# Gated mixing split between two engines, norms ahead of gates, and another order of the row tiles

## Chip, cores and metric

The kernel runs on the 8 cores of one Trainium2 chip. Each core takes two of the 16 graphs, and no core waits for another. The metric is the device time in microseconds of the slowest core, the median of several runs.

## What is computed

Four graph layers, each followed by a residual and a layer norm, over 16 graphs of 1024 nodes with 256 features. Layers 0 and 2 are gated: with the degree norm n of a node (layer 0 takes the absolute values of the adjacency),

```python
f_hom = einsum('bnm,bmd->bnd', adj, (x @ theta) * norm) * norm
f_het = x @ W_h
gate = sigmoid(x @ W_t + b_t)
out = elu(gate * f_hom + (1 - gate) * f_het)
x = layernorm(x + out)
```

Layer 1 multiplies three times by the row-normalised adjacency and sums the terms with four taps; layer 3 is one product with the adjacency and a bias. All is float32.

## The kernel before

Every core keeps both of its transposed adjacencies (4 MB each) in SBUF and goes through eight steps, `STEPS`: layer 0 of graph 0, layer 0 of graph 1, layer 1 of graph 0, and so on. Steps 0, 1, 4 and 5 are gated, 2 and 3 are the chain of layer 1, 6 and 7 the last layer. Each of the five engines has an instruction stream of its own, written out by hand in that order, and engines wait for each other only through counting semaphores (`signal("dve_last", ...)` and so on): the order of the lines in an engine's block is the order of its queue.

A step has two parts. In the first, TensorE multiplies each of eight row tiles of x (128 nodes) by the weights (`through_weights`, L458 for theta and W_h together, L472 for the gate's logits). To keep float32 accuracy a matrix is held as a high and a low part, so f = x theta becomes `f_hi` (ScalarE, L682) and `f_lo` (VectorE, L828). ScalarE copies f_het into `side` (L708), VectorE adds the bias to the logits (L821) and ScalarE takes their tanh (L643). In the second part TensorE multiplies adjacency blocks by f (`product`, L525), the first two or three output tiles together, the others one by one; between the output tiles 3 to 6 it transposes the next step's x (`turn`, L415), which ScalarE and VectorE split into `xt_hi` and `xt_lo` (L585, L813).

For a gated step the mixing runs in pairs of row tiles u. GpSimd turns tanh into the gate (`gates`, L1022: 0.5 tanh + 0.5). VectorE reads a finished product from PSUM and forms product times norm minus side (`read_last`, L869). GpSimd multiplies by the gate (L1029) and adds side (L1032) in `mix`. ScalarE takes relu and exp for the elu (`exponential`, L648, L650). VectorE forms the residual and its statistics (`residual`, L894, L898, L912 to L917), GpSimd the inverse deviation (L1039 to L1045), ScalarE the normalised x (`normalise`, L657). VectorE does `residual` for pairs 0 and 1 inside the step, behind output tiles 3 and 5; those of pairs 2 and 3 stand in the next step.

The product banks in PSUM are shared: in a gated step's first part TensorE waits for the read of the step before's last product (`dve_last`) ahead of the second tile's logits (L470) or of the third x bank (L453).

Steps 0 and 1 also inspect the adjacency while it is loaded. Row tiles of 128 x 1024 come through five staging buffers, issued by SP (L363), each when VectorE and ScalarE are done with the tile five places earlier (L354). VectorE tests a tile for values that a short float can't hold (`mask`, L774, L780), ScalarE sums its absolute values (`degrees`, L596). GpSimd makes the norm of a pair of tiles from two such sums (`find_norms`, L1003, L1006); f of a tile needs its norm. `LOOKS` says in front of which output tile each row tile is handled, alike for both engines: the key is (step, in the products or not, output tile). GpSimd also issues the loads of the transposed adjacency (L987, L995).

## Time and profile before

| | |
|---|---|
| median of 3 runs | 329.71 us (329.18 to 329.77) |
| the profiled execution's own time | 329.78 us |
| its span, on its slowest core (core 5) | 328.0 us |
| spans of the eight cores | 325.1 to 328.0 us |
| busy: PE, VectorE, GpSimd, ScalarE | 301.7, 218.7, 156.6, 153.3 us |

In the profile PE is TensorE's matmul queue, PEld its weight loads, DVE VectorE, ACT ScalarE, POOL GpSimd, SP the engine that issues most loads. "L869" is a line of the kernel. A row of a timeline has the start in us from the span's start, the duration, the engine, the operation, its output and inputs, and in brackets the time that the engine stood idle before it and what ended that.

### The profile page before, as it was taken

What the parts mean: (1) busy time and instruction counts of PE and PEld (TensorE: products, weight loads), DVE (VectorE), ACT (ScalarE), POOL (GpSimd) and SP (SyncE); (2) the same over time, 40 slices, a digit from 0 to 9 for tenths busy, and PEclk for the clock granted to TensorE, in tenths of its full rate; (3) what the DMA queues carried; (4) which work ended last, traced back from release to release, by engine and by line L of the source; (5) the groups of instructions that cost most, each with busy time, mean ns of one, the idle gap of its engine ahead of it and who ended that gap; (6) DMA issues with size and microseconds to landing.
All of it is one profiled execution on the core that took longest, in us unless ns stands there. A gap on an engine that the chain in (4) does not pass through costs nothing.

```text
span 328.0 us, 6049 instructions; the slowest of 8 cores (325.1 to 328.0 us)
## 1 busy us (share of the span) xinstructions
PE 301.7 (92%) x2244; PEld 287.3 (88%) x2244; DVE 218.7 (67%) x465; ACT 153.3 (47%) x335; POOL 156.6 (48%) x246
## 2 busy tenths in 40 slices
PE   2699897899969999999999999999999998999992
PEld 1588796789969999999999999889988997999991
DVE  0678379877997765458764438673798559967452
ACT  2677369493554353114432202473458426443522
POOL 0248289864979800005850001353673366974632
PEclk9999999599997999999999999999999999999997
DMA  7999999961000000000000000000000000000131
GB/s 191 273 334 313 270 341 314 311 214 55 3 0 1 2 2 0 2 0 2 1 2 0 2 0 2 1 3 0 2 0 3 0 2 0 1 2 1 66 130 68
DMA packets 6848, 23.89 MB, mean 73 GB/s; under 512 B 672, under 2 KB 1056, under 8 KB 6560
## 3 DMA queue, kind: packets, MB, share of 16 engines
q1 hardware_dynamic: 4608, 15.08, 14.4%
q0 software_dynamic: 2208, 8.39, 8.7%
q8 instruction: 20, 0.33, 0.4%
q14 instruction: 12, 0.10, 0.1%
HBM read 21.37 MB, written 2.10 MB: 72 GB/s over the span
## 4 chain that ended last, share of the span: by engine, by line
PE 60%; DVE 16%; POOL 10%; issue 5%; DMA 4%; ACT 3%; SPq 2%; POOLq 0%; DVEq 0%
PE product_ps L525 40%; PE x_ps L458 7%; DMA stage_adj<-in_adj_rows 4%; DVE y L898 4%; PE product_ps L458 4%; PE product_ps L472 3%; DVE y L894 3%; PE logit_ps L472 2%; POOL side L1063 2%; PE turn_ps L415 2%; DVE mixed L869 1%; POOL side L1067 1%; POOL rstd L1043 1%; DVE xt_lo L813 1%; DVE stats L912 1%
## 5 line engine op out<-in xcount | busy, mean ns | idle before, releaser
L525 PE MATMUL product_ps<-f_hi,adj 128*128 128x256 f32 x768 | 189.6, 287 | 2.7 <-DVE gate L821 1.2
L525 PE MATMUL product_ps<-f_lo,adj 128*128 128x256 f32 x768 | 186.1, 283 | 0.0
L525 PEld LDWEIGHTS product_ps<-f_hi,adj 128*128 128x128 f32 x768 | 147.0, 191 | 4.7 <-DVE gate L821 1.6
L525 PEld LDWEIGHTS product_ps<-f_lo,adj 128*128 128x128 f32 x768 | 147.2, 192 | 0.0
L1039 POOL TENSOR_SCALAR rstd<-mean_var 128x2 f32<-128x2 f32 x32 | 7.7, 239 | 111.7 <-DVE mean_var L917 111.1
L657 ACT ACTIVATE x<-y,shift,rstd 128x256 f32<-128x256 f32 x63 | 34.2, 596 | 31.6 <-POOL shift L1045 31.6
L585 ACT ACTIVATE xt_hi<-turn_ps 128x512 fp32r<-128x512 f32 x32 | 18.9, 596 | 61.1 <-PE turn_ps L415 61.1
L828 DVE SCALAR_TENSOR_TENSOR f_lo<-product_ps,norms,f_hi 128x256 fp32r<-128x256 f32 x40 | 19.2, 479 | 27.5 <-ACT f_hi L741 25.8
L458 PE MATMUL x_ps<-w_hi,xt_hi 128*128 128x512 f32 (+1 forms) x80 | 30.0, 375 | 3.9 <-DVE w_lo L923 3.8
L741 ACT ACTIVATE f_hi<-product_ps,norms 128x256 fp32r<-128x256 f32 x32 | 14.5, 473 | 34.6 <-PE product_ps L525 34.6
L813 DVE TENSOR_TENSOR xt_lo<-turn_ps,xt_hi 128x512 fp32r<-128x512 f32 x32 | 21.8, 684 | 12.3 <-ACT xt_hi L585 12.3
L458 PE MATMUL x_ps<-w_lo,xt_hi 128*128 128x512 f32 (+1 forms) x80 | 29.5, 369 | 0.0
L458 PE MATMUL x_ps<-w_hi,xt_lo 128*128 128x512 f32 (+1 forms) x80 | 29.1, 363 | 0.0
L842 DVE SCALAR_TENSOR_TENSOR side<-product_ps,norms,side 128x256 f32<-128x256 f32 x48 | 22.6, 474 | 9.7 <-PE product_ps L525 9.7
L1029 POOL TENSOR_TENSOR mixed<-mixed,gate 128x512 f32<-128x512 f32 x16 | 22.0, 1373 | 11.9 <-DVE mixed L869 11.9
L869 DVE SCALAR_TENSOR_TENSOR mixed<-product_ps,norms,side 128x256 f32<-128x256 f32 x32 | 14.6, 472 | 16.2 <-PE product_ps L525 16.2
L415 PE MATMUL turn_ps<-identity,x 128*128 128x128 f32 x128 | 19.8, 282 | 5.9 <-DMA x<-in_x 5.2
L1032 POOL TENSOR_TENSOR mixed<-mixed,side 128x512 f32<-128x512 f32 x16 | 24.5, 1530 | 1.3
L1043 POOL TENSOR_TENSOR rstd<-rstd,minus_half 128x2 f32<-128x2 f32 x32 | 23.2, 725 | 2.7
L898 DVE SCALAR_TENSOR_TENSOR y<-expo,y 128x512 f32<-128x512 f32 x16 | 21.8, 1365 | 0.5
L458 PEld LDWEIGHTS x_ps<-w_hi,xt_hi 128*128 128x128 f32 x80 | 16.3, 204 | 5.7 <-issue 4.2
L415 PEld LDWEIGHTS turn_ps<-identity,x 128*128 128x128 f32 x128 | 15.4, 146 | 6.1 <-issue 6.1
(93 smaller groups left out, 526.7 us busy)
## 6 DMA issues: line engine op xcount, KB each, us to landing
stage_adj<-in_adj_rows SPq DMA_DIRECT2D x16, 512.0 KB, 10.6
adj<-in_adj_t POOLq DMA_DIRECT2D x8, 512.0 KB, 10.0
adj<-in_adj_t POOLq DMA_DIRECT2D x2, 2048.0 KB, 15.0
x<-in_x SPq DMA_DIRECT2D x4, 512.0 KB, 7.6
stage_adj<-in_weights SPq DMA_DIRECT2D x1, 1024.0 KB, 5.8
out<-x SPq DMA_DIRECT2D x1, 1024.0 KB, 4.2
out<-x SPq DMA_DIRECT2D x3, 256.0 KB, 2.3
gate<-in_weights SPq DMA_DIRECT2D x1, 512.0 KB, 7.7
```

Source lines behind the costliest of these rows:

```text
L415: last = nc.tensor.transpose(turn_ps[u % 2][:, k, t * P:(t + 1) * P], xs[s][:, 2 * u + t, k * P:(k + 1) * P], identity[:, :])
L458: last = nc.tensor.matmul(x_bank(step, t)[:, 0:width * D], x_part[:, k, tile], w_part[:, k, first:first + width, :], start=n == 0, stop=n ...
L525: last = nc.tensor.matmul(product_bank(step, stage, t), block, f, start=(m == 0 and part is f_hi), stop=(m == T - 1 and part is f_lo))
L585: nc.scalar.activation(xt_hi[:, :, 2 * u * P:(2 * u + 2) * P], turn_ps[u % 2][:, :, :], ACT.Copy).then_inc(act_xt_hi.sem, 1)
L657: last = nc.scalar.activation(xs[step.slot][:, t, :], y_buffer(step, u)[:, t % 2, :], ACT.Identity, scale=rstd[:, t:t + 1], bias=shift[:, ...
L813: nc.vector.tensor_tensor(xt_lo[:, :, at], turn_ps[u % 2][:, :, :], xt_hi[:, :, at].bitcast(F32), ALU.subtract).then_inc(dve_xt.sem, 1)
L828: nc.vector.scalar_tensor_tensor(f_lo[:, b, t, :], source, scale, f_hi[:, b, t, :].bitcast(F32), ALU.mult, ALU.subtract).then_inc(dve_f.se ...
L842: nc.vector.scalar_tensor_tensor(side[:, t, :], source, norms[:, s, CONV + stage + 1, t:t + 1], side[:, t, :], ALU.mult, ALU.add).then_inc ...
L898: nc.vector.scalar_tensor_tensor(to, expo[:, u % 2], -1.0, to, ALU.add, ALU.add).then_inc(dve_y.sem, 1)
L1029: nc.gpsimd.tensor_tensor(mixed[:, u % 2], mixed[:, u % 2], pair(gate, u), ALU.mult).then_inc(pool_mul.sem, 1)
L1032: nc.gpsimd.tensor_tensor(mixed[:, u % 2], mixed[:, u % 2], pair(side, u), ALU.add).then_inc(pool_mix.sem, 1)
L1043: nc.gpsimd.tensor_tensor(at, at, minus_half[:, 0:2], ALU.pow).then_inc(pool_rstd.sem, 1)
```

## The change

`LOOKS` of the first graph: no row tile is handled in front of output tile 1 any more; tiles 2 and 3 come in front of output tile 2, tiles 4 and 5 in front of 3.

The mixing gate * h + (1 - gate) * side is split in another way. GpSimd's `gates` now makes 0.5 - 0.5 tanh, which is 1 - gate, multiplies side by it, and then turns it into the gate as 1 - (1 - gate): three operations per pair, ahead of the products. VectorE's `read_last` forms product * norm * gate and, with every second tile, adds side for the pair. `mix` is gone from GpSimd, and whatever waited for it waits for VectorE's `dve_mix`.

In GpSimd's order the gates of steps 0 and 1 stand behind all norms of the step (behind the loop over the pairs), and in step 1 also behind a weight split (L1111) and ahead of the inverse deviations of step 0's pairs 2 and 3. In steps 4 and 5 they stay inside the loop.

```diff
@@ -68,7 +68,7 @@
 
 LATE_SPLIT = 2
 
-LOOKS = ({(0, False, 0): [0, 1], (0, False, 1): [2, 3], (0, False, 2): [4], (0, False, 3): [5], (0, False, 4): [6],
+LOOKS = ({(0, False, 0): [0, 1], (0, False, 2): [2, 3], (0, False, 3): [4, 5], (0, False, 4): [6],
           (0, False, 5): [7]},
          {(0, True, 5): [0], (0, True, 6): [1], (0, True, 7): [2], (1, False, 0): [3], (1, False, 1): [4],
           (1, False, 2): [5], (1, False, 3): [6], (1, False, 4): [7]})
@@ -257,6 +257,7 @@
         dve_logit = signal("dve_logit", gated(T))
         dve_f = signal("dve_f", f_counts)
         dve_link = signal("dve_link", {CHAIN: 2 * T})
+        dve_mix = signal("dve_mix", gated(PAIRS))
         dve_last = signal("dve_last", every(T))
         dve_act = signal("dve_act", {0: PAIRS, 1: PAIRS, 2: PAIRS})
         dve_y = signal("dve_y", {0: PAIRS, 1: PAIRS, 2: PAIRS})
@@ -267,8 +268,8 @@
         pool_norm = signal("pool_norm", {0: PAIRS})
         pool_plain_shifted = signal("pool_plain_shifted", {CHAIN: 1})
         pool_gate = signal("pool_gate", gated(PAIRS))
-        pool_mul = signal("pool_mul", gated(PAIRS))
-        pool_mix = signal("pool_mix", gated(PAIRS))
+        pool_rest = signal("pool_rest", gated(PAIRS))
+        pool_kept = signal("pool_kept", gated(PAIRS))
         pool_h = signal("pool_h", {CHAIN: PAIRS})
         pool_side = signal("pool_side", {CHAIN: PAIRS, LAST: PAIRS})
         pool_var = signal("pool_var", every(PAIRS))
@@ -644,7 +645,7 @@
 
 
             def exponential(step, u):
-                act.wait_ge(pool_mix.sem, pool_mix.at(step, u + 1))
+                act.wait_ge(dve_mix.sem, dve_mix.at(step, u + 1))
                 nc.scalar.activation(expo[:, u % 2], mixed[:, u % 2], ACT.Relu, scale=-1.0).then_inc(act_relu.sem, 1)
                 act.wait_ge(act_relu.sem, act_relu.at(step, u + 1))
                 nc.scalar.activation(expo[:, u % 2], expo[:, u % 2], ACT.Exp, scale=-1.0).then_inc(act_exp.sem, 1)
@@ -666,7 +667,7 @@
             def side_free(step, t):
                 before = step.before()
                 if before.gated:
-                    act.wait_ge(pool_mix.sem, pool_mix.at(before, t // 2 + 1))
+                    act.wait_ge(dve_mix.sem, dve_mix.at(before, t // 2 + 1))
                 elif before.layer == CHAIN:
                     act.wait_ge(dve_act.sem, dve_act.at(before, t // 2 + 1))
                 else:
@@ -817,7 +818,7 @@
                 dve.wait_ge(pe_logit.sem, pe_logit.at(step, t + 1))
                 if t % 2 == 0 and step.gated_before():
 
-                    dve.wait_ge(pool_mix.sem, pool_mix.at(step.gated_before(), t // 2 + 1))
+                    dve.wait_ge(dve_mix.sem, dve_mix.at(step.gated_before(), t // 2 + 1))
                 nc.vector.tensor_tensor(gate[:, t, :], logit_bank(step, t), gate_bias[:, GATED.index(step.layer), :],
                                         ALU.add).then_inc(dve_logit.sem, 1)
 
@@ -866,8 +867,14 @@
                     nc.vector.tensor_tensor(y_buffer(step, u)[:, t % 2, :], source, side[:, t, :],
                                             ALU.add).then_inc(dve_last.sem, 1)
                     return
+                if t % 2 == 0:
+                    dve.wait_ge(pool_gate.sem, pool_gate.at(step, u + 1))
                 nc.vector.scalar_tensor_tensor(mixed[:, u % 2, t % 2, :], source, norm_of(step, t),
-                                               side[:, t, :], ALU.mult, ALU.subtract).then_inc(dve_last.sem, 1)
+                                               gate[:, t, :], ALU.mult, ALU.mult).then_inc(dve_last.sem, 1)
+                if t % 2 == 1:
+                    dve.wait_ge(dve_last.sem, dve_last.at(step, t + 1))
+                    nc.vector.tensor_tensor(mixed[:, u % 2], mixed[:, u % 2], pair(side, u),
+                                            ALU.add).then_inc(dve_mix.sem, 1)
 
 
             def statistics_free(step, u):
@@ -890,7 +897,7 @@
                     y_free(step, u)
                 if step.gated:
 
-                    dve.wait_ge(pool_mix.sem, pool_mix.at(step, u + 1))
+                    dve.wait_ge(dve_mix.sem, dve_mix.at(step, u + 1))
                     nc.vector.scalar_tensor_tensor(to, mixed[:, u % 2], 0.0, x_pair, ALU.max,
                                                    ALU.add).then_inc(dve_act.sem, 1)
                     dve.wait_ge(dve_act.sem, dve_act.at(step, u + 1))
@@ -1019,17 +1026,13 @@
             def gates(step, u):
                 pool.wait_ge(act_gate.sem, act_gate.at(step, 2 * u + 2))
                 pool.sem_inc(waits_apart, 1)
-                nc.gpsimd.tensor_scalar(pair(gate, u), pair(gate, u), 0.5, 0.5, ALU.mult,
+                nc.gpsimd.tensor_scalar(pair(gate, u), pair(gate, u), -0.5, 0.5, ALU.mult,
+                                        ALU.add).then_inc(pool_rest.sem, 1)
+                pool.wait_ge(pool_rest.sem, pool_rest.at(step, u + 1))
+                nc.gpsimd.tensor_tensor(pair(side, u), pair(side, u), pair(gate, u), ALU.mult).then_inc(pool_kept.sem, 1)
+                pool.wait_ge(pool_kept.sem, pool_kept.at(step, u + 1))
+                nc.gpsimd.tensor_scalar(pair(gate, u), pair(gate, u), -1.0, 1.0, ALU.mult,
                                         ALU.add).then_inc(pool_gate.sem, 1)
-
-
-            def mix(step, u):
-                pool.wait_ge(dve_last.sem, dve_last.at(step, 2 * u + 2))
-                pool.wait_ge(pool_gate.sem, pool_gate.at(step, u + 1))
-                nc.gpsimd.tensor_tensor(mixed[:, u % 2], mixed[:, u % 2], pair(gate, u),
-                                        ALU.mult).then_inc(pool_mul.sem, 1)
-                pool.wait_ge(pool_mul.sem, pool_mul.at(step, u + 1))
-                nc.gpsimd.tensor_tensor(mixed[:, u % 2], mixed[:, u % 2], pair(side, u), ALU.add).then_inc(pool_mix.sem, 1)
 
 
             def inverse_deviation(step, u):
@@ -1049,7 +1052,7 @@
             def side_free(step, u):
                 before = step.before()
                 if before.gated:
-                    pool.wait_ge(pool_mix.sem, pool_mix.at(before, u + 1))
+                    pool.wait_ge(dve_mix.sem, dve_mix.at(before, u + 1))
                 elif before.layer == CHAIN:
                     pool.wait_ge(dve_act.sem, dve_act.at(before, u + 1))
                 else:
@@ -1091,8 +1094,6 @@
                 if step.place == 0:
                     for m in FIRST_LOADS[0]:
                         load_adj(0, m)
-                if before is not None and before.gated:
-                    mix(before, PAIRS - 1)
                 if before is not None and step.gated and step.layer:
                     inverse_deviation(before, 2)
                 for u in range(PAIRS):
@@ -1111,27 +1112,24 @@
                         nc.gpsimd.tensor_tensor(w_lo[:, :, PLACE[FIRST], :], weight_f32(FIRST),
                                                 w_hi[:, :, PLACE[FIRST], :].bitcast(F32),
                                                 ALU.subtract).then_inc(second_lo_made, 1)
-                    if step.gated:
+                    if step.gated and step.layer:
                         gates(step, u)
-                    elif u in (1, 3) and before.layer != LAST:
+                    elif not step.gated and u in (1, 3) and before.layer != LAST:
                         inverse_deviation(before, 2 + u // 2)
                     if before is not None and step.gated and step.layer and u == 0:
                         inverse_deviation(before, 3)
+                if step.layer == 0:
+                    for u in range(PAIRS):
+                        gates(step, u)
                 if step.place == 1:
                     inverse_deviation(before, 2)
-                if step.gated:
-                    mix(step, 0)
                 if step.place == 0:
                     load_second(0)
                 if step.place == 1:
                     inverse_deviation(before, 3)
-                if step.gated:
-                    mix(step, 1)
                 if step.place == 0:
                     load_second(1)
                 inverse_deviation(step, 0)
-                if step.gated:
-                    mix(step, 2)
                 if step.place == 0:
                     find_norms(STEPS[1], 0)
                     load_second(2)
```

## Rows read from the trace of the kernel before

**Rows 1.** the page, busy us, share of the span and instructions of each engine

```profile
PE 301.7 (92%) x2244; PEld 287.3 (88%) x2244; DVE 218.7 (67%) x465; ACT 153.3 (47%) x335; POOL 156.6 (48%) x246
```

**Rows 2.** timeline of PE, core 5: where it stood idle between start and end

```profile
34.14 0.39 PE L525 MATMUL product_ps<-f_hi,adj 128*128 128x256 f32 x1 [1.15 <-DVE gate L821]
...
58.30 0.58 PE L472 MATMUL product_ps<-w_hi,xt_hi 128*128 128x256 f32 x1 [3.17 <-DVE mixed L869]
...
97.81 0.39 PE L458 MATMUL product_ps<-w_hi,xt_hi 128*128 128x256 f32 x1 [2.05 <-DVE mixed L869]
...
278.73 0.38 PE L458 MATMUL product_ps<-w_hi,xt_hi 128*128 128x256 f32 x1 [1.62 <-DVE mixed L869]
...
284.95 0.39 PE L525 MATMUL product_ps<-f_hi,adj 128*128 128x256 f32 x1 [0.45 <-DVE f_lo L828]
```

**Rows 3.** timeline of DVE, the tail of step 0

```profile
43.36 0.69 DVE L813 TENSOR_TENSOR xt_lo<-turn_ps,xt_hi 128x512 fp32r<-128x512 f32 x1 [0.58 <-ACT xt_hi L585]
...
44.99 1.68 DVE L898 SCALAR_TENSOR_TENSOR y<-expo,y 128x512 f32<-128x512 f32 x1
...
50.32 1.41 DVE L894 SCALAR_TENSOR_TENSOR y<-mixed,x 128x512 f32<-128x512 f32 x1
51.76 1.67 DVE L898 SCALAR_TENSOR_TENSOR y<-expo,y 128x512 f32<-128x512 f32 x1
...
57.77 0.48 DVE L869 SCALAR_TENSOR_TENSOR mixed<-product_ps,norms,side 128x256 f32<-128x256 f32 x1
```

**Rows 4.** single lines: duration min/median/max in ns, first and last start

```profile
L894 DVE SCALAR_TENSOR_TENSOR y<-mixed,x x16: 680/1005/1770, 44.0 to 285.8; 128x512 f32<-128x512 f32 x16
...
L898 DVE SCALAR_TENSOR_TENSOR y<-expo,y x16: 691/1662/1812, 45.0 to 286.5; 128x512 f32<-128x512 f32 x16
...
L905 DVE TENSOR_TENSOR y<-y,x x8: 691/692/1146, 144.8 to 216.4; 128x512 f32<-128x512 f32 x8
...
L1022 POOL TENSOR_SCALAR gate<-gate x16: 616/619/1635, 25.7 to 259.7; 128x512 f32<-128x512 f32 x16
...
L1029 POOL TENSOR_TENSOR mixed<-mixed,gate x16: 1287/1294/2193, 40.5 to 279.1; 128x512 f32<-128x512 f32 x16
```

**Rows 5.** timeline of POOL, the tail of step 0

```profile
49.88 1.30 POOL L1029 TENSOR_TENSOR mixed<-mixed,gate 128x512 f32<-128x512 f32 x1 [0.16 <-DVE mixed L869]
51.26 1.62 POOL L1032 TENSOR_TENSOR mixed<-mixed,side 128x512 f32<-128x512 f32 x1
```

**Rows 6.** timeline of ACT, core 5, first part of step 1

```profile
62.77 0.64 ACT L648 ACTIVATE expo<-mixed 128x512 f32<-128x512 f32 x1 [2.61 <-POOL mixed L1032]
...
68.90 1.07 ACT L596 ACTIVATE f_hi<-stage_adj 128x1024 fp32r<-128x1024 f32 x1
```

**Rows 7.** windows: length, busy PE PEld DVE ACT POOL, then PE clock, DMA share, GB/s

```profile
62.00:64.00 2.00, 2.00 (x9) 1.82 (x8) 2.00 (x3) 1.20 (x3) 1.83 (x3) 0.50 1.17 338
...
68.00:70.00 2.00, 2.00 (x14) 1.74 (x13) 1.26 (x2) 2.00 (x7) 0.89 (x2) 1.00 0.29 103
```

**Rows 8.** timeline of ACT, core 3, the last row tile

```profile
68.71 1.06 ACT L596 ACTIVATE f_hi<-stage_adj 128x1024 fp32r<-128x1024 f32 x1 [0.24 <-DMA stage_adj<-in_adj_rows]
```

**Rows 9.** timeline of SP, core 5, the issue of the last row tile

```profile
57.95 0.33 SPq L363 DMA_DIRECT2D stage_adj<-in_adj_rows  x1
```

**Rows 10.** timeline of POOL, core 5, steps 0 and 1

```profile
30.00 1.63 POOL L1022 TENSOR_SCALAR gate<-gate 128x512 f32<-128x512 f32 x1 [1.01 <-ACT gate L643]
...
72.88 1.30 POOL L1111 TENSOR_TENSOR w_lo<-y,w_hi 128x512 fp32r<-128x512 f32 x1
```

**Rows 11.** the page's groups: xcount, busy us, mean ns of one, idle before

```profile
L657 ACT ACTIVATE x<-y,shift,rstd 128x256 f32<-128x256 f32 x63 | 34.2, 596 | 31.6 <-POOL shift L1045 31.6
...
L1043 POOL TENSOR_TENSOR rstd<-rstd,minus_half 128x2 f32<-128x2 f32 x32 | 23.2, 725 | 2.7
```

**Rows 12.** timeline of DVE, core 5, the products of step 1

```profile
85.64 0.68 DVE L813 TENSOR_TENSOR xt_lo<-turn_ps,xt_hi 128x512 fp32r<-128x512 f32 x1
...
91.83 1.69 DVE L894 SCALAR_TENSOR_TENSOR y<-mixed,x 128x512 f32<-128x512 f32 x1
```

## The prediction

> **What bounds the kernel now.** The first line of the page shows a TensorE-bound kernel: PE is busy for 92% of 328.0 us [rows 1]. So an edit that adds or removes no matmul can win only what PE idles, or loses at the lower clock. The second view is PE's timeline, kept to rows with an idle time in brackets. Much of its idle time lies at the very start, ahead of anything touched here, and at the end, after PE's last product. In between the reader is to see five stalls [rows 2]: 1.15 before the first products of step 0, 3.17 where step 1's logits need the last read of step 0's products, 2.05 at the same seam of steps 1 and 2, 1.62 at that of steps 5 and 6, and 0.45 after it. Four of them name VectorE; that is all this change can reach.
>
> Why is VectorE late? Its timeline in step 0's tail shows work without a gap from 43.36 to 58.25, the end of L869 for row tile 7 [rows 3], while PE stands from 55.13. Three operations of that stretch (L898, L894, L898) take 1.68, 1.41 and 1.67; the same lines have minima of 0.69 and 0.68 [rows 4]. The POOL timeline tells why: the multiply L1029 runs to 51.18 and L894 ends 0.55 later; the add L1032 runs to 52.88 and L898 ends 0.55 later [rows 3, 5]. A VectorE operation with two SBUF inputs does its work only when POOL's operation is over; L869, which reads PSUM, keeps its 0.45 to 0.48.
>
> Last comes ACT's timeline after the seam. The exponential of step 0's last pair waits 2.61 for POOL's mix [rows 6], and ACT works through from there to PE's next products. So in step 1 not PE is the pacer but ACT, and PE's lower clock (0.50, which is 1.2 GHz, in 62 to 64, after the 3.17 us in which PE did nothing) [rows 7] is partly hidden.
>
> **The change, part by part.** I keep core 5's old times.
>
> *Mix moved.* Each gated pair loses L1029 and L1032 on POOL (1.29 and more each) and gets, on POOL and earlier, a second pass over the gate (0.62, as L1022) and a multiply of side (1.29, as L1029) [rows 4]. On VectorE L869 only swaps an operand; one add of 128x512 is new, 0.69 like L905 [rows 4], 16 in all, 11 us of a 67% busy engine [rows 1]. The bounds of one add are 0.69 and 1.15, L905's extremes.
>
> *Step 0's tail.* Gone from VectorE: 0.99 + 0.73 + 0.98 = 2.7, since POOL has no mix left there. New ahead of L869 of tile 7: two adds, 1.4, of which 0.58 fall in the wait for xt_hi at 43.36 [rows 3]. Net 1.9; the 3.17 us become about 1.3. The add of the last pair comes after L869 and is not on PE's wait.
>
> *Step 1's start.* The exponential no longer waits for POOL, which alone would bring ACT forward by 2.6, with VectorE's earlier logits by up to 3.5. Against that stand the row tiles of the second graph. On core 3 ACT waits 0.24 for the last one, which lands at 68.71 [rows 8]; on core 5 it is issued at 57.95 [rows 9], once VectorE has masked the tile whose buffer it takes. That mask moves by the 1.9 of the tail, and so does the landing if the DMA needs as long as now. I take 1.9. Below: the DMA share falls from 1.17 to 0.29 only after 68 [rows 7], so all may land no sooner: 0.3. Above: 3.5.
>
> *Norms first, row tiles moved.* In step 0 a gate operation of 1.63 stands before the last norm [rows 10]; without it that norm, f and the logits that PE awaits come sooner, by at most the 1.15 of [rows 2]. But row tiles 2 and 3 are now handled after f of tile 1 and its turns, so the norm behind them comes about 1.4 later (an estimate: two turns of 0.6 [rows 11] and smaller work now stand ahead of them on ACT), with the seven adj loads queued on POOL after it, and the last row load on SP waits for tile 2's buffer. The DMA is full anyway. I take +0.5, between -1.4 and +1.15. In step 0 the four gates then stand on POOL beside products; the first is needed only when three tiles' products end together, so nobody waits.
>
> *Step 1's products.* All gates of step 1 now stand behind L1111 (1.30) [rows 10], and ahead of the inverse deviations of step 0's last two pairs, which normalise, ACT's next turn and VectorE wait for in that order. Last degree: 68.90 - 1.9, 1.07 [rows 6] and some 0.2 for its accumulator; norms 1.0, most of it one operation like L1043 [rows 11]; L1111 1.3: the gates start at 70.55. A pair costs 0.62 + 1.29 + 0.62 and three handovers of 0.08 as between the two of [rows 5], 2.8; four give 11.2, plus an estimated 1.3 for meetings with VectorE: 83.05. Inverse deviation 1.6 (four small operations, the longest 0.73), two normalisations 1.1, a turn of about the same size 0.6 [rows 11]: ACT hands over at 86.35. VectorE's turn stood at 85.64 [rows 12], 83.74 with the 1.9: 2.6 later. After it three blocked operations, each some 1.7 as at 91.83 [rows 12], shrink by 1.0 and one add costs 0.7: 2.3 back. Sum -0.3, between -2 and +1. The seam's stall stays near its 2.05.
>
> That VectorE and POOL block each other is the row reading of [rows 3, 5]. The Trainium skill (page "SBUF — State Buffer", section "Who interferes with whom") makes it a rule: a VectorE instruction with two SBUF inputs and a GpSimd one that reads SBUF exclude each other for the whole instruction, and the first to start wins. This speaks against the change too, as the gates now run beside step 1's residuals: six operations, each waiting for half of a 1.29, put VectorE's turn 4.3 later and the sum at 2.2, which is 327.6.
>
> *Layer 2 (steps 4, 5).* The gates stay interleaved, 2.2 longer per pair, ahead of one inverse deviation. POOL is half idle [rows 1] and ACT meets this a few tenths later, under matmuls; if that cover went, step 4's product would start up to 2.2 later. In step 5's tail the relief is by the medians 2 x (1.66 - 0.69) + 2 x (1.0 - 0.68) = 2.6 [rows 4], less 0.8 for adds: 1.8 for the 1.62 and part of the 0.45 [rows 2]. I take 1.8 (0.5 to 2.07). The seam of steps 4 and 5 hardly stalls now: 0.
>
> **Sum:** 0.5 + 1.9 - 0.3 + 1.8 = 3.9 us off the profiled execution's own 329.8 (span 328.0, 1.8 around it): **325.9 us**. The median of the runs is 329.7, so nothing is to be added.
>
> **Rivals.**
> *Fuller gain.* Rows land in time on every core and ACT runs through: 1.15 + 3.5 + 0 + 2.07 = 6.7, **323.1**. For it: ACT shows no DMA wait on core 5 [rows 6]. Against: core 3 [rows 8], and the slowest core counts.
> *Rows no sooner.* Step 1 gives 0.3 instead of 1.9: 2.3, **327.5**. For it: the DMA share [rows 7]. Against: the load's issue hangs on VectorE's mask.
> *Slower: POOL's queue in step 1.* The four gates become the bound. The other terms give 4.2; they are eaten when VectorE's turn comes at 83.74 + 2.3 + 4.2 = 90.24, hence when the gates end at 86.9, or 4.1 us a pair. The price taken is 2.8 (3.1 with meetings). For it: L1022 has taken 1.63 and L1029 2.19 [rows 4]; at 1.63 + 2.19 + 1.63 and handovers a pair costs 5.65, the gates end at 93.15, 6.2 past the point: **336**. Against: such lengths came beside masks, which are over by then.
> *No relief.* If the long L894 and L898 have another cause than POOL, the adds push every tail by 0.8 and step 1's by 2: about 4 lost against 3 won from the removed wait, **331**. Against: [rows 3, 5], twice to the hundredth.
>
> **How the numbers follow.** About 0.2% (0.66 us) can be told from no change. Chances: forecast 0.5; fuller gain 0.17; rows no sooner 0.18; POOL's queue 0.11; no relief 0.04. Nearly all of the first three are faster; 0.02 of the forecast and 0.02 of the third end within 0.2%, with 0.02 of POOL's queue: faster 0.81, same 0.06, slower 0.13. The range reaches from 322.0, the bounds of the fuller gain apart, to 329.0, which leaves out the slower cases and little more.
>
> **What would show it.** Right: L894 and L898 near 0.69 in the tails of steps 0, 4 and 5; step 1's first stall near 1.3; no ACT wait at the exponential; the 1.62 gone. Wrong: ACT waiting on the last row tile until 68.7; POOL's four gates in step 1 ending after 87 and ACT's normalise waiting on them; a longer stall at the seam of steps 1 and 2. L1029's multiply slower than 2 us in its new place would break the forecast.

## The result, and the profile after

The changed kernel takes **326.9 us** (median of 7 runs, 326.5 to 328.9); the kernel before, run beside it, 329.7. The ratio is 0.992, with a 95% interval of 0.989 to 0.995: faster, by 2.8 us on the medians, under one per cent. The ratios leave out the few executions in which one die ran at a lower clock and took 3 to 7% longer. The profiled execution took 326.74 us with a span of 324.9 on core 7; the other cores' spans go down to 321.7.

First the page of the changed kernel: busy us, share of the span and instructions of each engine, to be laid beside [rows 1].

```profile
PE 298.6 (92%) x2244; PEld 283.9 (87%) x2244; DVE 219.4 (68%) x481; ACT 152.9 (47%) x335; POOL 143.3 (44%) x246
```

VectorE got its 16 adds and is busy hardly longer (218.7 before), because it no longer spends time inside operations that POOL holds up. POOL lost 13.3 us. PE lost 3.1 us of busy time with the same 2244 matmuls; one reason is that the stretches at the lower clock behind the first two seams are no longer there (last section).

The timeline of PE, core 7, the rows that stood idle; they answer to [rows 2].

```profile
26.91 0.39 PE L473 MATMUL product_ps<-w_hi,xt_hi 128*128 128x256 f32 x1 [1.08 <-DVE gate L822]
...
36.19 0.35 PE L526 MATMUL product_ps<-f_hi,adj 128*128 128x256 f32 x1 [0.52 <-DMA adj<-in_adj_t]
37.44 0.36 PE L526 MATMUL product_ps<-f_hi,adj 128*128 128x256 f32 x1 [0.30 <-DMA adj<-in_adj_t]
38.70 0.35 PE L526 MATMUL product_ps<-f_hi,adj 128*128 128x256 f32 x1 [0.31 <-DMA adj<-in_adj_t]
39.94 0.35 PE L526 MATMUL product_ps<-f_hi,adj 128*128 128x256 f32 x1 [0.30 <-DMA adj<-in_adj_t]
57.44 0.38 PE L473 MATMUL product_ps<-w_hi,xt_hi 128*128 128x256 f32 x1 [1.36 <-DVE mixed L872]
66.78 0.39 PE L473 MATMUL product_ps<-w_hi,xt_hi 128*128 128x256 f32 x1 [0.59 <-DVE gate L822]
70.26 0.39 PE L473 MATMUL logit_ps<-w_hi,xt_hi 128*128 128x256 f32 x1 [1.01 <-DVE gate L822]
...
85.97 0.39 PE L526 MATMUL product_ps<-f_hi,adj 128*128 128x256 f32 x1 [0.78 <-DVE mixed L872]
88.97 0.63 PE L416 MATMUL turn_ps<-identity,x 128*128 128x128 f32 x4 [0.83 <-DVE xt_lo L814]
92.45 0.63 PE L416 MATMUL turn_ps<-identity,x 128*128 128x128 f32 x4 [0.94 <-DVE xt_lo L814]
97.95 0.38 PE L459 MATMUL product_ps<-w_hi,xt_hi 128*128 128x256 f32 x1 [0.80 <-DVE mixed L872]
```

Read from the top: in step 0's first part PE now waits 1.08 for VectorE's bias add to the logits (L822), and step 0's products wait four times for adjacency blocks, 1.43 us in all. The seam of steps 0 and 1 stalls 1.36 instead of 3.17. In step 1's first part PE waits 0.59 and 1.01 for that bias add. In step 1's products stand three waits (0.78, 0.83, 0.94) where core 5 of the kernel before had one of 0.70, and the seam behind them fell from 2.05 to 0.80. The 1.62 of steps 5 and 6 has no row any more.

The tail of step 0 on VectorE, answering to [rows 3]:

```profile
44.94 0.68 DVE L901 SCALAR_TENSOR_TENSOR y<-mixed,x 128x512 f32<-128x512 f32 x1
45.66 0.69 DVE L905 SCALAR_TENSOR_TENSOR y<-expo,y 128x512 f32<-128x512 f32 x1
...
51.16 0.68 DVE L901 SCALAR_TENSOR_TENSOR y<-mixed,x 128x512 f32<-128x512 f32 x1
51.88 0.69 DVE L905 SCALAR_TENSOR_TENSOR y<-expo,y 128x512 f32<-128x512 f32 x1
```

L901 and L905 are the old L894 and L898, which took 1.41 to 1.68 here. Over the whole kernel, as single lines (min/median/max in ns), beside [rows 4]:

```profile
L876 DVE TENSOR_TENSOR mixed<-mixed,side x16: 691/693/1103, 41.4 to 275.3; 128x512 f32<-128x512 f32 x16
...
L901 DVE SCALAR_TENSOR_TENSOR y<-mixed,x x16: 680/683/1406, 44.9 to 282.2; 128x512 f32<-128x512 f32 x16
...
L905 DVE SCALAR_TENSOR_TENSOR y<-expo,y x16: 692/694/1670, 45.7 to 282.9; 128x512 f32<-128x512 f32 x16
```

The medians fell from 1005 and 1662 to 683 and 694; the new add L876 costs 693.

ACT on core 7, where it stood idle in step 1, answering to [rows 6, 8]:

```profile
58.04 1.06 ACT L597 ACTIVATE f_hi<-stage_adj 128x1024 fp32r<-128x1024 f32 x1 [0.97 <-DMA stage_adj<-in_adj_rows]
...
61.92 1.06 ACT L597 ACTIVATE f_hi<-stage_adj 128x1024 fp32r<-128x1024 f32 x1 [0.61 <-DMA stage_adj<-in_adj_rows]
...
68.64 1.06 ACT L597 ACTIVATE f_hi<-stage_adj 128x1024 fp32r<-128x1024 f32 x1 [1.38 <-DMA stage_adj<-in_adj_rows]
...
86.52 1.09 ACT L658 ACTIVATE x<-y,shift,rstd 128x256 f32<-128x256 f32 x2 [10.64 <-POOL shift L1048]
```

The exponential has no wait left. In its place ACT waits for row tiles, up to the last one at 68.64, and later 10.64 us for POOL's shift. The POOL timeline says why:

```profile
82.21 1.60 POOL L1032 TENSOR_TENSOR side<-side,gate 128x512 f32<-128x512 f32 x1
83.90 0.94 POOL L1034 TENSOR_SCALAR gate<-gate 128x512 f32<-128x512 f32 x1
84.92 0.23 POOL L1042 TENSOR_SCALAR rstd<-mean_var 128x2 f32<-128x2 f32 x1
```

The gates of step 1 began at 72.25 and end at 84.84, 3.15 us a pair, and the inverse deviation of step 0's pair 2 stands behind them.

**Where the time went.** To compare kernels, the span is cut where VectorE starts a residual: the first one of step 0 (A), the first one that stands in step 1 (B), the first in step 2 (C), the first in step 4 (D). Each entry is the median over the eight cores of the lengths, worked out from the start times of L894 (before) or L901 in VectorE's timelines; the end is that of VectorE's last operation. All kernels of this document stand in it.

| kernel | start to A | A to B | B to C | C to D | D to end | us (median) | ratio to before, 95% interval |
|---|---|---|---|---|---|---|---|
| before | 42.96 | 32.01 | 23.05 | 132.83 | 92.34 | 329.7 to 330.0 | 1 |
| changed | 44.27 | 30.55 | 23.02 | 132.33 | 89.80 | 326.9 | 0.992 (0.989 to 0.995) |
| changed, old row tile places | 42.95 | 30.56 | 23.02 | 132.32 | 89.80 | 325.6 | 0.988 (0.985 to 0.990) |
| changed, adj loads first | 43.48 | 30.75 | 23.01 | 132.35 | 89.81 | 326.5 | 0.989 (0.986 to 0.991) |
| before, new row tile places | 45.06 | 31.96 | 23.06 | 132.84 | 92.33 | 331.3 | 1.004 (1.002 to 1.006) |
| changed, gates in the loop | 49.84 | 32.81 | 21.69 | 132.33 | 89.81 | 332.5 | 1.008 (1.005 to 1.010) |
| before, norms first alone | 43.14 | 31.96 | 23.05 | 132.81 | 92.32 | 329.4 | 0.998 (0.996 to 0.9995) |
| changed, inverse deviations among gates | 44.10 | 30.86 | 20.97 | 132.33 | 89.82 | 325.6 | 0.985 (0.982 to 0.989) |
| old row tile places and that | 42.83 | 30.96 | 20.96 | 132.32 | 89.80 | 324.4 | 0.983 (0.980 to 0.985) |
| old row tile places, adj loads first | 42.94 | 30.26 | 23.00 | 132.33 | 89.81 | 326.5 | 0.989 (0.986 to 0.992) |
| changed, spare work in step 5 | 44.92 | 31.07 | 23.01 | 132.33 | 94.02 | 331.6 | 1.005 (1.003 to 1.007) |
| both, second half later | 43.26 | 29.34 | 20.96 | 132.34 | 89.80 | **321.4** | 0.975 (0.971 to 0.979) |
| before, second half later | 43.52 | 31.98 | 23.07 | 132.89 | 92.32 | 331.3 | 1.004 (1.002 to 1.006) |

The first stretch scatters with the loads (kernels that are alike up to A, as the changed one and that with spare work, differ by 0.65); the last two agree to a few hundredths wherever nothing in them was edited. So the change lost 1.3 in step 0, won 1.5 from there to the first residual of step 1, nothing in B to C, 0.5 in C to D and 2.5 in layer 2 and after.

### The profile page after: what moved, and what is told of

Read it like the earlier page. It is cut to its first block, busy times and chain, and to the rows that moved or that the text cites. A ratio compares the mean times of both kernels' runs of the same rounds, so it can differ in the third digit from the quotient of the medians.

```text
span 324.9 us, 6065 instructions; the slowest of 8 cores (321.7 to 324.9 us)
## 1 busy us (share of the span) xinstructions
PE 298.6 (92%) x2244; PEld 283.9 (87%) x2244; DVE 219.4 (68%) x481; ACT 152.9 (47%) x335; POOL 143.3 (44%) x246
## 4 chain that ended last, share of the span: by engine, by line
PE 61%; DVE 13%; DMA 10%; POOL 8%; issue 4%; ACT 3%; DVEq 0%; POOLq 0%; SPq 0%; ACTq 0%
PE product_ps L526 41%; PE x_ps L459 9%; DMA adj<-in_adj_t 4%; DMA stage_adj<-in_adj_rows 4%; PE turn_ps L416 3%; PE product_ps L459 3%; DMA gate<-in_weights 2%; PE logit_ps L473 2%; DVE y L905 2%; PE product_ps L473 2%; POOL side L1032 2%; DVE y L901 2%; DVE xt_lo L814 1%; PE logit_ps L459 1%; DVE f_lo L829 1%
## 5 line engine op out<-in xcount | busy, mean ns | idle before, releaser
L459 PE MATMUL x_ps<-w_hi,xt_hi 128*128 128x512 f32 (+1 forms) x80 | 29.3, 366 | 3.1 <-DVE w_lo L930 3.0
L843 DVE SCALAR_TENSOR_TENSOR side<-product_ps,norms,side 128x256 f32<-128x256 f32 x48 | 22.6, 474 | 9.7 <-PE product_ps L526 9.7
L459 PE MATMUL x_ps<-w_lo,xt_hi 128*128 128x512 f32 (+1 forms) x80 | 28.7, 359 | 0.0
L872 DVE SCALAR_TENSOR_TENSOR mixed<-product_ps,norms,gate 128x256 f32<-128x256 f32 x32 | 14.8, 475 | 14.7 <-PE product_ps L526 14.7
L1032 POOL TENSOR_TENSOR side<-side,gate 128x512 f32<-128x512 f32 x16 | 21.6, 1349 | 1.3
L597 ACT ACTIVATE f_hi<-stage_adj 128x1024 fp32r<-128x1024 f32 x16 | 16.9, 1059 | 5.4 <-DMA stage_adj<-in_adj_rows 5.0
L775 DVE SCALAR_TENSOR_TENSOR abs_adj<-stage_adj,abs_adj 128x1024 int32<-128x1024 int32 x14 | 17.1, 1220 | 2.9 <-DMA stage_adj<-in_adj_rows 2.6
```

What stands on the lines that cost most here:

```text
L459: last = nc.tensor.matmul(x_bank(step, t)[:, 0:width * D], x_part[:, k, tile], w_part[:, k, first:first + width, :], start=n == 0, stop=n ...
L597: nc.scalar.activation(unread, stage_adj[:, r, :].rearrange("p (t d) -> p t d", d=D), ACT.Abs, accum_out=sums[:, step.slot, 0, m:m + 1]).t ...
L775: nc.vector.scalar_tensor_tensor(odd_bits, tile, SIGN_OR_LOW_BITS, odd_bits, ALU.bitwise_and, ALU.bitwise_or).then_inc(dve_masked.sem, 1)
L843: nc.vector.scalar_tensor_tensor(side[:, t, :], source, norms[:, s, CONV + stage + 1, t:t + 1], side[:, t, :], ALU.mult, ALU.add).then_inc ...
L1032: nc.gpsimd.tensor_tensor(pair(side, u), pair(side, u), pair(gate, u), ALU.mult).then_inc(pool_kept.sem, 1)
```

## The experiments

**1. Old places of the row tiles.** The first graph's row tiles back in their old places, all else as changed.

```diff
-(0, False, 2): [2, 3], (0, False, 3): [4, 5],
+(0, False, 1): [2, 3], (0, False, 2): [4], (0, False, 3): [5],
```

> The changed kernel with the row tiles of the first graph in their old places (2 and 3 in front of output tile 1, 4 in front of 2, 5 in front of 3). Theory A (moving the row tiles delays the norm of tiles 2 and 3, with it the seven adjacency loads behind it on GpSimd, and so step 0's products): the four short waits of PE for adj blocks in step 0 (1.43 us in all in the changed kernel) are gone, and the time is 1.0 to 1.5 us below the changed kernel's 326.9, at 325.4 to 325.9. Rival B (the adj blocks are late because the DMA engines are full, or because of the gates' new place): waits remain over 1 us, time within 0.5 of 326.9. Rival C: PE's stall before the first products comes back by as much as the waits save: same time, other stall.

325.6 us, and start to A 1.32 shorter than in the changed kernel: all of what step 0 had lost. GpSimd issues the seven loads at 21.66 on core 7, against 23.00 in the changed kernel. The waits for adj get fewer, but don't go: PE's timeline of the slowest core keeps three of 0.26 to 0.30. So theory A has the price right; that the waits vanish was wrong.

Nor are these waits the whole price. The row tiles 4 and 5 now come as a pair in front of output tile 3, and VectorE masks both before the bias add that PE's next logits wait for. In the changed kernel, core 7:

```profile
23.97 2.54 DVE L775 SCALAR_TENSOR_TENSOR abs_adj<-stage_adj,abs_adj 128x1024 int32<-128x1024 int32 x2
26.43 0.42 DVE L822 TENSOR_TENSOR gate<-product_ps,constants 128x256 f32<-128x256 f32 x1
```

That is the 1.08 at 26.91, and every core of the changed kernel has such a wait, 0.99 to 1.09. With the old places, in this experiment, no core waits over 0.42 at once for a bias add in step 0. As medians over the cores, PE's waits for adj in step 0 are 1.10 in the changed kernel and 0.52 here; its waits for VectorE ahead of the products are 1.06 and 0.51. So the price has two parts of about the same size, and theory A names one of them.

**2. Adjacency loads first.** `find_norms(step, u + 1)` and the seven `load_adj` change places in the loop of step 0.

```diff
-                    if step.layer == 0 and u + 1 < PAIRS:
-                        find_norms(step, u + 1)
                     if step.place == 0 and u == 0:
                         for m in FIRST_LOADS[1]:
                             load_adj(0, m)
+                    if step.layer == 0 and u + 1 < PAIRS:
+                        find_norms(step, u + 1)
```

> The changed kernel with GpSimd issuing the seven adjacency loads ahead of the norm of tiles 2 and 3 instead of behind it. Theory A (the issue time decides): they are issued some 2 us or more sooner, PE's waits for adj in step 0 fall from 1.43 to under 0.5. The row tiles then meet them on the DMA sooner, so stage_adj lands later by up to 1; net time 0 to 1.3 us below the changed kernel's 326.9. Rival B (DMA full anyway): the waits for adj fall by less than 0.3 and the time is 326.5 to 328, as row tiles land later by as much.

The loads are issued at 15.4 (core 7), and on six of the eight cores no wait of PE for adj of 0.2 or more is left; core 7 keeps one of 1.12. The first wait of step 0's products on the slowest core is for a gate, 0.38. Start to A gains 0.8 of the 1.3, the total 0.4, inside the intervals. What stays on every core is the wait for the bias add behind the two masks, 1.00 to 1.38. So the issue time bears on when the blocks land, and the DMA was not simply full.

**3. The row tiles alone, on the kernel before.** The same edit of `LOOKS` as in the change.

> The kernel before with the row tiles alone moved, mixing and order of the gates as they were. Theory A: waits of PE for adj blocks appear in step 0's products (1 us and more); time 0.5 to 1.5 above the kernel before's 329.7. Rival B (the move is harmless): 329.2 to 330.2, no such waits. Rival D (the move alone takes f of tile 1 from behind a row tile and wins): 328.5 or less.

331.3 us, slower by 0.2 to 0.6%; start to A is 2.1 longer and nothing else moves. PE's timeline of the slowest core shows what it bought and what it lost:

```profile
34.12 0.39 PE L525 MATMUL product_ps<-f_hi,adj 128*128 128x256 f32 x1 [1.16 <-DVE gate L821]
...
40.50 0.36 PE L525 MATMUL product_ps<-f_hi,adj 128*128 128x256 f32 x1 [1.11 <-DMA adj<-in_adj_t]
```

On this core the 1.15 of [rows 2] is still there, and a wait for adj stands behind it. But five of the eight cores have no wait for adj of 0.2 or more, and start to A is longer on them too. What all eight have is a new wait of 1.21 to 1.29 for the bias add near 27, behind two masks in a row, and one of 0.35 to 0.37 for f_lo behind it. So the time is as theory A had it, the cause in the main another. This part of the change is a loss with either way of mixing.

**4. Gates back in the loop.** In steps 0 and 1 each pair's gates stand among the norms again, now with three operations.

```diff
-                    if step.gated and step.layer:
+                    if step.gated:
                         gates(step, u)
...
-                if step.layer == 0:
-                    for u in range(PAIRS):
-                        gates(step, u)
```

> The changed kernel with the gates of steps 0 and 1 back inside the loop over the pairs, so that each norm from the second on stands behind a gate of three operations (2.5 to 3 us a pair). Theory (norms first pays): f of tiles 4 to 7 comes later in step 0, PE stalls ahead of step 0's first products, and time is 1 to 4 us above the changed kernel, 328 to 331. Rival (the norms have slack; ACT and the row tiles set the pace in both steps): within 0.5 of 326.9; in step 1 the inverse deviations could even come sooner, since gates no longer pile up at its end: 326.0.

332.5 us, 5.6 above the changed kernel and more than the 1 to 4 expected. POOL's timeline, core 7, step 0:

```profile
26.35 0.69 POOL L1029 TENSOR_SCALAR gate<-gate 128x512 f32<-128x512 f32 x1
27.12 2.22 POOL L1032 TENSOR_TENSOR side<-side,gate 128x512 f32<-128x512 f32 x1
29.43 0.62 POOL L1034 TENSOR_SCALAR gate<-gate 128x512 f32<-128x512 f32 x1
30.12 0.22 POOL L1010 TENSOR_SCALAR norms<-sums 128x2 f32<-128x2 f32 x1
```

The norm of tiles 4 and 5 starts at 30.12, behind 3.7 us of gates, and PE waits for what hangs on it:

```profile
32.23 0.79 PE L459 MATMUL x_ps<-w_hi,xt_hi 128*128 128x512 f32 x1 [2.43 <-DVE f_lo L829]
...
38.37 0.39 PE L526 MATMUL product_ps<-f_hi,adj 128*128 128x256 f32 x1 [1.90 <-DVE gate L822]
```

In step 1 it costs 2.3 in A to B and gives 1.3 back in B to C, where the inverse deviations no longer stand behind four gates.

**5. Norms first alone, on the kernel before.** The old gate, one operation per pair, behind all norms of steps 0 and 1.

> The kernel before with norms first alone: its one gate operation per pair stands behind all norms in steps 0 and 1, mixing and row tiles as before. Theory (norms first is there to pay for the two operations more that the split puts into the loop; with one operation per pair the norms lose little): step 0's products start up to 1.15 sooner, of which the waits for adj take half; in step 1 the row tiles set the pace; 329.0 to 329.8 against 329.9. Rival (norms first is worth by itself what leaving it out cost the changed kernel, 5.6): 325 to 327.

329.4 us against 330.0, ratio 0.996 to 0.9995: at the edge of what can be told, and no stretch moves by over 0.2. PE's 1.15 ahead of the products is gone from the slowest core's timeline; four waits for adj of 0.30 to 0.53, 1.45 together, stand in its place. Experiments 4 and 5 together: norms first wins next to nothing by itself, and without it the split, with the new row tile places, loses.

**6. Inverse deviations among the gates of step 1.** GpSimd's order alone.

```diff
                 if step.layer == 0:
                     for u in range(PAIRS):
                         gates(step, u)
-                if step.place == 1:
-                    inverse_deviation(before, 2)
+                        if step.place == 1 and u in (1, 2):
+                            inverse_deviation(before, u + 1)
                 if step.place == 0:
                     load_second(0)
-                if step.place == 1:
-                    inverse_deviation(before, 3)
```

> The changed kernel with GpSimd's order in step 1 alone changed: gates 0, gates 1, inverse deviation of step 0's pair 2, gates 2, inverse deviation of pair 3, gates 3 (instead of four gates, then both inverse deviations). Theory (GpSimd's queue of gates holds ScalarE's normalise and with it PE's turns in step 1's products): ScalarE's wait of 10.6 us for the shift is cut by 4 or more; PE's stalls at the turns (0.83 and 0.94) and the 0.78 for a read vanish; the stretch from the first residual of step 1 to step 2 is 1.0 to 1.6 shorter; time 325.3 to 326.0 against the changed kernel's 326.9. Rival (VectorE's own work is the bound there, the stalls return in another place, at the seam of steps 1 and 2): within 0.4 of 326.9.

325.6 us; B to C falls by 2.05, and no other stretch moves beyond the scatter. ACT's timeline of the slowest core, core 6:

```profile
82.77 1.09 ACT L658 ACTIVATE x<-y,shift,rstd 128x256 f32<-128x256 f32 x2 [6.09 <-POOL shift L1048]
...
87.83 1.09 ACT L658 ACTIVATE x<-y,shift,rstd 128x256 f32<-128x256 f32 x2 [2.30 <-POOL shift L1048]
```

The 10.64 became 6.09, and of PE's stalls of 0.78, 0.83 and 0.94 one of 0.97 is left. The theory holds and took the gain too small (1.0 to 1.6).

**7. Experiments 1 and 6 together.**

> Both the old places of the row tiles and the inverse deviations between the gates of step 1. If the two costs lie in different steps and are on PE's path, the gains add: 325.63 (old places alone) less what the interleaving gives (0.9 to 1.6), 324.0 to 324.8. If ScalarE's earlier start of step 1 only lets the row tiles of the second graph set the pace, the sum is smaller: 325.2 or more.

324.4 us. Start to A has the one gain and B to C the other, so the two lie in different places and add.

**8. Experiments 1 and 2 together.**

> Old places of the row tiles and the seven adjacency loads issued ahead of the norm of tiles 2 and 3. Theory A (issue time decides): no wait for adj blocks left in step 0 (0.85 with the old places alone), 324.8 to 325.4 against 325.6. Rival B (DMA engines full, what adj wins the row tiles lose): 325.5 to 326.5.

326.5 us, not below experiment 1; start to A is the same within the scatter (42.94 and 42.95). With the loads issued some 6 us sooner no wait for adj is left on the slowest core, but PE waits for gates instead (0.48 and 0.70). Theory A is wrong here, rival B's figure holds. Whether it is late row tiles that make the gates late was not separated from other causes.

**9. Spare work in step 5.** GpSimd gets two operations of the old mix's size per pair in step 5, in the places where `mix` stood, on buffers that nobody reads any more. The result is the same; the work is extra. The function, without its calls:

```diff
+            def spare_work(step, u):
+                pool.wait_ge(dve_mix.sem, dve_mix.at(step, u + 1))
+                pool.sem_inc(waits_apart, 1)
+                nc.gpsimd.tensor_tensor(pair(gate, u), pair(gate, u), pair(side, u), ALU.mult).then_inc(spare, 1)
+                pool.wait_ge(spare, u + 1)
+                nc.gpsimd.tensor_tensor(pair(gate, u), pair(gate, u), pair(side, u), ALU.add)
```

> The changed kernel with the old mix's two GpSimd operations put back as spare work in step 5 alone: once a pair is mixed, GpSimd multiplies and adds 128x512 of two buffers that nobody reads any more. Theory (GpSimd's two-input operations hold VectorE's): in the tail of step 5 L901 and L905 go from 0.69 back to 1.4 to 1.8, and L876's add may grow too; PE's stall at the seam of steps 5 and 6, gone in the changed kernel, is back with 1.5 to 2.5; time 1.5 to 2.5 above 326.9. Rival (VectorE was late for another reason, as the wait for the mix): L901 and L905 stay under 0.8 and time is within 0.4 of 326.9.

331.6 us, 4.7 above the changed kernel, and D to end is 4.2 longer: more than the 1.5 to 2.5 expected. POOL and VectorE on the slowest core, core 4, the tail of step 5 (one timeline each; the lines stand one further down in this kernel, L902 and L906 are the two of the residual):

```profile
273.78 1.29 POOL L1042 TENSOR_TENSOR gate<-gate,side 128x512 f32<-128x512 f32 x1
275.16 1.62 POOL L1044 TENSOR_TENSOR gate<-gate,side 128x512 f32<-128x512 f32 x1
```

```profile
274.12 1.51 DVE L902 SCALAR_TENSOR_TENSOR y<-mixed,x 128x512 f32<-128x512 f32 x1
275.66 1.67 DVE L906 SCALAR_TENSOR_TENSOR y<-expo,y 128x512 f32<-128x512 f32 x1
```

POOL's multiply ends at 275.07 and L902 0.56 later, at 275.63; the add ends at 276.78 and L906 0.55 later, at 277.33. These are the lengths and the gaps of [rows 3, 5], made with operations that share no data with the residual. The rival is out: it is POOL's operation itself and not a wait for its result. Why it costs 4.2 and not 2: PE stalls 2.61 at the seam on every core, and on seven of them the granted clock is lower after it. The windows of PE behind the seam on core 4 (columns as in [rows 7]):

```profile
279.00:281.00 2.00, 1.07 (x5) 1.07 (x6) 1.97 (x5) 0.00 (x0) 1.71 (x4) 0.75 0.01 4
281.00:283.00 2.00, 2.00 (x11) 2.00 (x11) 1.54 (x4) 0.53 (x2) 1.92 (x2) 0.50 0.00 0
283.00:285.00 2.00, 2.00 (x17) 2.00 (x16) 1.97 (x2) 1.31 (x4) 2.00 (x3) 0.89 0.00 0
```

If the clock is 0.50 from 279.93 on, where PE starts again, the engine does the work of some 3.3 us until 285, 1.7 less than at the full clock (an estimate from these windows). Not all of it shows in the time. Core 3 kept 1.00 behind the same 2.61, and there D to end is 93.08, 3.3 longer than in the changed kernel; on the seven others it is 93.7 to 95.1. So the stall and the waits around it make 3.3, and the lower clock goes with 0.6 to 2.1 on top.

**10. The second half of graph 2's adjacency later.** On top of experiment 7, one load of 2 MB is issued behind the second norm of step 1.

```diff
                 if step.place == 0:
                     find_norms(STEPS[1], 0)
-                    load_second(2)
...
                         find_norms(step, u + 1)
+                    if step.place == 1 and u == 0:
+                        load_second(2)
```

> The best version so far (old places of the row tiles, inverse deviations between the gates of step 1, 324.39) with the load of the second half of graph 2's adjacency issued some 9 us later, behind the second norm of step 1. Theory (step 1's start is set by row tiles of graph 2 that share the DMA with these 2 MB): the last two row tiles land sooner, VectorE's waits for them (2.08 and 0.78 in that version) fall by 1.5 or more together, step 1's products start 1 to 2 us earlier, time 322.5 to 323.8, if the half lands before its first product needs it. Rival (the row tiles were limited by their issue, or the late half now makes the products wait for adj): waits for adj in step 1's products, time 324 to 327.

**321.4 us**, below the range that the theory gave, and the fastest here: 0.975 of the kernel before. A to B falls by 1.6. The load is issued at 58.28 in place of 51.39 (slowest cores), and ACT, which in experiment 7 waited 1.59 and 0.99 for the last two row tiles, waits for none. In experiment 7 (core 4):

```profile
64.04 1.06 ACT L597 ACTIVATE f_hi<-stage_adj 128x1024 fp32r<-128x1024 f32 x1 [1.59 <-DMA stage_adj<-in_adj_rows]
...
67.12 1.06 ACT L597 ACTIVATE f_hi<-stage_adj 128x1024 fp32r<-128x1024 f32 x1 [0.99 <-DMA stage_adj<-in_adj_rows]
```

With the late load (core 7):

```profile
63.72 1.05 ACT L597 ACTIVATE f_hi<-stage_adj 128x1024 fp32r<-128x1024 f32 x1
...
65.69 1.07 ACT L597 ACTIVATE f_hi<-stage_adj 128x1024 fp32r<-128x1024 f32 x1
```

On core 7 PE has no stall of 0.2 or more from 58 to 85 any more. The stretches account for 1.2 to 1.6 of the 2.95; the rest lies in the scatter of the first stretch and of the runs.

**11. The same on the kernel before.**

> The kernel before with the load of the second half of graph 2's adjacency issued later, behind the second norm of step 1, and nothing else. Theory (in the kernel before, step 1's start is set by VectorE's late reads, GpSimd's mix and PE's lower clock after the 3.17 us stall, and the row tiles only come next; the split moved the limit to them): the gain is under half of the 2.95 us that the same move gave the version with the split: 328.9 to 330.0 against 329.9. Rival (the row tiles were the limit in the kernel before too, and the split gained nothing there): 326.5 to 327.5.

331.3 us, which neither expected. The stretches tell the two effects apart. A to B, where the row tiles would have paid, is 31.98 after 32.01: nothing. On the slowest core ACT still waits 2.63 for POOL's mix and for no row tile. The loss stands behind it: here the load is queued behind the mix of step 0's last pair, is issued at 64.94, and lands too late for the products of that core (two others wait 1.06 and 1.15, the other five not):

```profile
79.96 0.36 PE L525 MATMUL product_ps<-f_hi,adj 128*128 128x256 f32 x1 [2.22 <-DMA adj<-in_adj_t]
```

So the row tiles were not the limit of step 1's start in the kernel before; the split made them so.

## Why the prediction held, and where it did not

The forecast was 325.9 with a range of 322.0 to 329.0; the time is 326.9. The sign and the main mechanism held; one term had the wrong sign, and others were too small. That the total came within 1.0 is in part luck: the wrong term missed by 1.8, and 1.5 came back from gains set too small (0.3 in step 1's products, 0.5 behind them, 0.7 in layer 2).

- **Mix moved, and the relief of VectorE: right.** The residual's operations are back at 0.68 and 0.69 in the tails of steps 0, 4 and 5, and the add costs 0.69, the value taken. Experiment 9 shows the cause by putting it back, so the rival "no relief" is out. That rival priced its loss at 0.8 a tail; with the relief taken away in step 5 alone, D to end is 1.7 longer than in the kernel before (94.02 and 92.34).
- **Step 0's tail: right.** Predicted stall 1.3, measured 1.36.
- **Step 1's start: right in kind, 1.9 taken, 1.5 measured.** The limit named, the row tiles of the second graph, is the one that holds (experiments 10 and 11). It swallowed most of what the shorter stall gave. The time lies between the forecast and the rival "rows no sooner" (0.3 for this term), and ACT's wait for the last row tile until 68.64, listed as a sign against the forecast, did appear on core 7.
- **Norms first, row tiles moved: the step that was wrong.** +0.5 was taken, between -1.4 and +1.15; A comes 1.3 later. One mechanism was named (the norm of tiles 2 and 3 later, and with it the seven loads behind it on GpSimd) and then set aside with "the DMA is full anyway". The row tile places cost 1.3 with the split and 2.1 without it (experiments 1 and 3), and experiment 2, which issues the loads sooner, gets 0.8 of it back. The other mechanism was in no term: two row tiles in front of one output tile hold VectorE for 2.54, and PE stands 0.99 to 1.09 on every core for the bias add behind them. Without the split this wait is 1.21 to 1.29, and most cores have no wait for adj at all. And the 1.15 ahead of the products, counted as a gain, went without a gain: experiment 5 has the waits for adj in its place (1.45). What was late next stood in no row of the kernel before.
- **Step 1's products: the sum right, out of two parts that cancel.** Predicted 2.6 lost to POOL's queue and 2.3 back from the relief. B to C is 23.02 after 23.05, and in experiment 6, where two and three gates still stand ahead of the two inverse deviations, 2.05 of the queue's price is gone, which puts the relief at 2.08 or more. Gates of 3.15 us a pair that end at 84.84 answer to 3.1 and 83.05. The seam's stall did not stay near 2.05, as the text had it: it fell to 0.80, and the time went into three waits ahead of it. The 0.5 in C to D was in no term. The lower clock behind the 2.05 is not its cause on all cores: cores 1, 3, 4 and 7 of the kernel before kept 1.00 there and are as long (132.79 to 132.85). On these PE waits 0.98 to 1.01 for f_lo (L828) some 7 us behind the seam, which no core of the changed kernel does, while a later wait for side (L842, now L843) grows from 0.24 to 0.81; the difference, some 0.43, is most of the 0.5. No experiment separates this further.
- **The Trainium skill's rule** (page "SBUF — State Buffer", section "Who interferes with whom"): in step 1 L901 and L905 did meet POOL's gates, with 1.09 and 1.66 (core 7, at 81.57 and 82.70), and POOL's L1032 took 1.60 there. The rule is borne out, by experiment 9 most plainly. The sum of 4.3 for such meetings in step 1 was too large: six times half of 1.29 is 3.9, and in the timeline of core 7 they lengthen VectorE's operations between 76.86 and 84.4 by 2.0 in all (0.29, 0.37, 0.41, 0.97).
- **Layer 2: right, and larger.** 1.8 taken, 2.5 measured, above the 2.07 of its upper bound. That bound was the sum of the stalls [rows 2] and left out what else the relief does to this stretch; which part that is was not tried.
- **A reading of [rows 2]:** all five stalls there name VectorE, not four. No term hangs on it.
- **The rival "POOL's queue"** did not decide: the gates ended 2.1 before its point of 86.9 (on another core's clock), though the queue is real, as experiment 6 shows.

The terms as measured: -1.3 + 1.5 + 0 + 0.5 + 2.5 = 3.2 on the spans of the cores, against 3.9 predicted and 2.8 on the medians of the runs.

## What to carry to other kernels

When a step is moved on one queue, follow every load that is issued behind it to the matmul that needs it: "the DMA is full" is no reason to price a later issue at nothing. Follow every small operation behind it too: two masks in a row on VectorE cost PE about 1 us here, by the bias add behind them. Work put on an idle engine should not stand ahead of small operations that other engines wait for; the same gates cost 5.6 us or nothing by their place alone, and 2.05 more by the eight small operations behind them. And when a stall has been shortened, look for the transfer that comes next: spreading loads by when they are needed, which gained nothing before the split, gave 1.6 in its stretch after it.

## What was not expected of the hardware

A stall of PE can cost more than its length. After the 3.17 of step 0's seam in the kernel before, the granted clock is 0.50 (1.2 GHz) for the six us from 58 to 64 on core 5; the 2.05 of the next seam has it too, the 1.62 of steps 5 and 6 has not. Windows of the kernel before, core 5:

```profile
58.00:60.00 2.00, 1.70 (x7) 1.71 (x8) 2.00 (x4) 0.35 (x2) 1.68 (x1) 0.50 1.10 303
60.00:62.00 2.00, 2.00 (x6) 1.52 (x6) 2.00 (x4) 0.16 (x1) 1.92 (x2) 0.50 1.05 293
...
99.00:101.00 2.00, 2.00 (x12) 2.00 (x11) 1.67 (x2) 0.61 (x2) 1.92 (x3) 0.50 0.00 0
...
281.00:283.00 2.00, 2.00 (x19) 2.00 (x18) 1.97 (x2) 1.61 (x4) 2.00 (x3) 1.00 0.00 0
```

The length of the stall does not settle it. At the second seam all eight cores of the kernel before stall 2.04 to 2.06; on cores 0, 2, 5 and 6 the clock falls to 0.50 behind it, on cores 1, 3, 4 and 7 it stays at 1.00. Core 4, where PE starts again at 95.41:

```profile
96.00:98.00 2.00, 2.00 (x19) 2.00 (x18) 1.43 (x4) 0.90 (x3) 1.92 (x2) 1.00 0.00 0
```

In experiment 4 four cores show 0.50 after shorter stalls, of 1.75 to 1.90.

In the changed kernel, whose stall at the first seam is 1.36, the same stretch shows the full clock (core 7):

```profile
58.00:60.00 2.00, 2.00 (x13) 1.56 (x12) 2.00 (x5) 1.96 (x5) 0.68 (x1) 1.00 1.06 272
60.00:62.00 2.00, 2.00 (x14) 1.74 (x13) 1.90 (x4) 1.36 (x4) 0.00 (x0) 1.00 1.08 326
```

The 2.61 of experiment 9 brought the low clock back on seven of eight cores, and with it 0.6 to 2.1 us on top of what the eighth paid. At step 1's start in the kernel before it hardly shows in the time: in experiments 3, 5 and 11 one core each kept 1.00 behind its stall of some 3.15, and A to B is 31.95 to 32.01 there, as on most cores whose clock fell; only where the fall lasted twice as long is it more, 32.55 to 32.81. So the same lower clock cost next to nothing in one place and 0.6 us and more in another.
